# Graph kernel: every second partial count is added by VectorE straight from PSUM

### What is the reference?

```python
e = leaky_relu(a_src[src] + a_dst[dst])        # layer 0, 8 heads
m = segment_max(e, dst); ex = exp(e - m[dst])
out = segment_sum(ex / segment_sum(ex, dst)[dst] * h[src], dst)
...
h = edge_feats                                  # layer 1
for W in (W_mlp1, W_mlp2, W_mlp3):
    h = SILU_2MOM * silu(h @ W / sqrt(W.shape[0]))
...
summed = segment_sum(x[src], dst)               # layer 3
```

### Which lines change?

For odd pairs ScalarE's copy is left out: VectorE reads the 125x626 f32 counts in PSUM as an operand of its add. Even pairs go as before. TensorE, before it writes a set of banks again, waits for ScalarE's copy of an even pair or for VectorE's add of an odd pair.

```diff
+def through_act(n):
+    return n % 2 == 0
+
+def pairs_through_act(n):
+    return (n + 1) // 2
...
+        def count_psum(n):
+            return PS[:NP, 2 * (n % 3):2 * (n % 3) + 2, :].rearrange("p a n -> p (a n)")[:, 0:HALF]
...
-                if n >= 3:
-                    pe.wait_ge(s_cnt_left, n - 2)
+                if n >= 3 and through_act(n - 3):
+                    pe.wait_ge(s_cnt_left, pairs_through_act(n - 2))
+                elif n >= 3:
+                    pe.wait_ge(s_cnt_flushed, n - 2)
...
-            pe.wait_ge(s_cnt_left, NPAIR)
+            pe.wait_ge(s_cnt_flushed, NPAIR)
...
-                psv = PS[:NP, 2 * (n % 3):2 * (n % 3) + 2, :].rearrange("p a n -> p (a n)")[:, 0:HALF]
-                A(cnt_ev[:, n % 3, :], psv, ACT.Copy).then_inc(s_cnt_left, 1)
+                A(cnt_ev[:, n % 3, :], count_psum(n), ACT.Copy).then_inc(s_cnt_left, 1)
...
             for n in range(NPAIR):
-                counts_out(n)
+                if through_act(n):
+                    counts_out(n)
...
             def flush_counts(n, word):
-                dve.wait_ge(s_cnt_left, n + 1)
+                if through_act(n):
+                    dve.wait_ge(s_cnt_left, pairs_through_act(n + 1))
+                else:
+                    dve.wait_ge(s_cnt_ps, n + 1)
...
-                v.tensor_tensor(dstv, cnt_ev[:, n % 3, :], dstv, ALU.add).then_inc(s_cnt_flushed, 1)
+                counts = cnt_ev[:, n % 3, :] if through_act(n) else count_psum(n)
+                v.tensor_tensor(dstv, counts, dstv, ALU.add).then_inc(s_cnt_flushed, 1)
```

### Where does the old version spend its time?

How to read it: one execution, slowest core, us unless ns; L and a number is a source line. 1 busy time by engine, 2 the same in 40 slices (tenths; PEclk the granted TensorE clock), 3 DMA queues, 4 the chain that set the end, 5 groups by cost and what they waited for, 6 DMA issues and landing times.

```text
span 1660.9 us, 24154 instructions
## 1 busy us (share of the span) xinstructions
PE 1450.7 (87%) x7829; PEld 789.2 (48%) x7829; DVE 1307.3 (79%) x2042; ACT 732.7 (44%) x1577; POOL 494.1 (30%) x492
## 2 busy tenths in 40 slices
PE   2988998457888784899999999889999999999997
PEld 1465445313433332766666666755444444444443
DVE  8786999997999998599999998798577556631232
ACT  1285665357556554555555554450344333402000
POOL 1788888710010012176666663000000000011000
PEclk9989998778999997799999999989999999999999
DMA  4201000144121111276666666002011202120000
GB/s 139 50 6 9 7 7 6 37 125 118 58 66 41 53 39 57 84 209 191 197 193 188 195 193 117 1 1 73 4 51 59 67 26 76 51 76 1 13 19 30
DMA packets 66713, 121.71 MB, mean 73 GB/s; under 512 B 12641, under 2 KB 31187, under 8 KB 66526
## 3 DMA queue, kind: packets, MB, share of 16 engines
q0 software_dynamic: 23232, 59.37, 14.6%
q1 hardware_dynamic: 41976, 57.57, 10.7%
q10 hardware_dynamic: 1446, 4.03, 0.7%
HBM read 105.52 MB, written 15.22 MB: 73 GB/s over the span
## 4 chain that ended last, share of the span: by engine, by line
PE 39%; DVE 22%; issue 17%; POOL 14%; DVEq 4%; DMA 2%; ACT 2%; POOLq 0%; ACTq 0%
PE PS L1205 19%; POOL recs L653 14%; DVE arena L1884 6%; PE PS L1271 5%; PE PS L1170 5%; DVE arena L2023 4%; DVE arena L1880 3%; PE PS L1256 2%; PE PS L1267 2%; DVE arena L2015 2%; DVEq L2033 1%; DVEq L2023 1%; PE PS L1132 1%; DVE arena L2014 1%; DVE cnt_d L1665 1%
## 5 line engine op out<-in xcount | busy, mean ns | idle before, releaser
L1205 PE MATMUL PS<-arena 128*125 128x512 f32 x640 | 275.0, 592 | 0.0
L653 POOL DMA_INDIRECT recs<-arena x170 | 242.3, 1426 | 89.9 <-issue 89.3
L1539 ACT ACTIVATE arena<-arena,gslot 128x32 f32<-128x32 f32 x832 | 182.0, 307 | 145.4 <-DVE arena L2006 145.3
L705 POOL DMA_INDIRECT arena<-xup,gidx x208 | 197.5, 950 | 114.2 <-issue 49.0
L998 PE MATMUL PS<-arena 125*128 125x512 f32 (+1 forms) x480 | 190.5, 535 | 44.0 <-DVE arena L1884 43.9
L1081 PE MATMUL PS<-arena 128*32 128x128 f32 (+1 forms) x3328 | 218.7, 305 | 8.2 <-DVE arena L2015 2.2
L1081 PEld LDWEIGHTS PS<-arena 128*32 128x32 f32 x3328 | 169.5, 109 | 108.3 <-ACT arena L1539 55.4
L2015 DVE TENSOR_TENSOR arena<-PS,arena 128x768 f32<-128x768 f32 x208 | 195.3, 939 | 0.0
L1205 PEld LDWEIGHTS PS<-arena 128*125 128x125 f32 x640 | 120.1, 188 | 154.6 <-issue 154.1
L998 PEld LDWEIGHTS PS<-arena 125*128 125x128 f32 x480 | 86.0, 191 | 148.4 <-issue 78.0
L712 POOL CAST arena<-cnt_s 125x1250 f32<-125x1250 uint16 x10 | 12.5, 1302 | 468.9 <-PE PS L1205 468.9
(11 more groups left out here) (330 smaller groups left out, 2132.7 us busy)
## 6 DMA issues: line engine op xcount, KB each, us to landing
arena<-in_spline_wT SPq DMA_DIRECT2D x16, 1024.0 KB, 5.3
arena<-uv_rows SPq DMA_DIRECT2D x14, 610.4 KB
arena<-h_rows SPq DMA_DIRECT2D x26, 256.0 KB, 4.1
h_rows<-arena SPq DMA_DIRECT2D x24, 256.0 KB, 2.8
arena<-xup,gidx POOLq DMA_INDIRECT x208, 4.2
recs<-arena POOLq DMA_INDIRECT x170
xup<-arena SPq DMA_DIRECT2D x10, 250.0 KB
out<-x_sb SPq DMA_DIRECT2D x10, 250.0 KB
```

What stands on the lines that cost most here:

```text
L653: pool.indirect_dma_start(out=recs, out_offset=bass.IndirectOffsetOnAxis(pos[:, c:c + 1], 0), in_=rec[:, c, :], in_offset=None).then_inc(s ...
L705: pool.indirect_dma_start(out=ring[:, m, :], out_offset=None, in_=xup, in_offset=bass.IndirectOffsetOnAxis(gidx[:, par, m:m + 1], 0))\
L1205: return t.matmul(PS[:NP, y2_bank(half, b), :], lhs[:, (k * HB + b) * NP:(k * HB + b + 1) * NP], w[:, k * D:(k + 1) * D], start=(first and ...
L1539: ins = A(sel4[:, s, y * DB:(y + 1) * DB], eq4[:, m // 4, s * DB:(s + 1) * DB], ACT.Copy, scale=gslot[:, par, c + R_Y + y:c + R_Y + y + 1])
```

### How long did it take before?

| What | Value |
|---|---|
| measured, median of 3 | 1673.36 us |
| profiled execution | 1662.79 us |
| its span | 1660.9 us |
| VectorE busy, whole span | 1307.3 us, 79% |
| ScalarE busy, whole span | 732.7 us, 44% |
| counts stage, 180 to 200 us: VectorE busy | 19.98 of 20 us |
| same stretch: TensorE, ScalarE, GpSimd busy | 18.75, 12.08, 16.34 us |
| ScalarE's copy of one pair (L1372) | 104 times, 692 ns each |
| VectorE's add of one pair (L1814) | 104 times, 474 ns each |

### Faster or slower?

The kernel now needs 1.0% more time.

The changed kernel takes 1684.31 us (median of 10 runs, 1681.79 to 1687.42). The kernel before, in 10 runs, takes 1666.71 us (1660.81 to 1673.47). The ratio is 1.0102, 95% interval 1.0081 to 1.0124: 17.6 us slower. The first three runs of the kernel before, with their median of 1673.36, lay 6.7 us above that longer series. The profiled executions took 1662.79 and 1685.72 us, 22.9 apart, so single traces show a little more than the medians.

The account below looks back on a forecast made before the run. The prediction took VectorE to set the pace in the counts stage: 16.4 us of longer adds less 1.1 us of slack gave 15.3 us more, for 1688 us, between 1680 and 1694; slower by over 0.5%: 91%.

Parts of the forecast that it names:

- VectorE paces the counts stage: Counts stage, 148 to 273 us: VectorE idles only 6.0 us, so ScalarE's removed copies lie off the path.
- the longer add: VectorE's odd adds in the counts stage: about 791 ns with the f32 PSUM operand instead of 475, 316 ns more each.
- The new wait of TensorE: TensorE's wait for the add of pair n-3 costs nothing; that add precedes pair n's one-hots, for which it waits anyway.
- The stage's growth, 16.4 us: Counts stage on VectorE: 316 ns more for each of 52 odd pairs, 16.4 us.
- The slack of 1.1 us: Before the heads: softmax terms end at 397.33 us, heads begin at 398.42, so about 1.1 us of VectorE's delay is absorbed.
- the MLP slips by less than VectorE: The MLP, waiting for four maxima, starts later, but by less than VectorE's delay, as it had waited for scattered records.
- A lower granted clock behind the longer wait: TensorE after its longer wait: a lower granted clock, or a shorter queue, could add a microsecond or two.

### Why was the prediction right, and which term was too small?

**VectorE paces the counts stage: right.** It was predicted that VectorE is full there and that ScalarE's copies are off the path. From 160 to 260 us VectorE is busy 99.64 of 100 us before and 99.87 after. With ScalarE's copies put back and only VectorE's operand changed, the kernel took 1682.17 us, against 1684.31 with the whole change and 1665.54 to 1666.71 without it. Halving ScalarE's work in the stage was worth nothing.

**The main cause, the longer add: right.** It was predicted that an add with the f32 operand takes 791 ns instead of 475. It took 792. Each of the 52 odd adds is 0.32 us longer on the engine that sets the pace. With GpSimd's scatters left out of the stage in both kernels, the one with the longer adds was still 17.3 us slower (1677.87 against 1660.60 us), of 17.6 with them. The reason is the f32 operand and not PSUM: with ScalarE writing f32 copies of the odd pairs into SBUF, and VectorE adding those, the add took 800 ns. Whether its four bytes or the mix with uint16 is what costs, no run separates. The Trainium skill, "VectorE: DVE Perf Modes", section "The perf-mode tier table", gives `tensor_tensor` twice the rate with bf16 in SBUF, and the plain rate with fp32 in SBUF and with any PSUM operand. The trace agrees in which adds are fast: 475 ns for the 16-bit one (here uint16), against 800 and 792.

**The new wait of TensorE costs nothing: right.** In the changed kernel TensorE's matmuls of the stage wait for one-hots, as before, and not for adds; its granted clock is 1.00 from 160 to 260 us in both.

**The stage's growth, 16.4 us: too small. This is the term that was mis-sized.** The prediction multiplied 52 adds by 316 ns and took all other VectorE instructions as unchanged. From the first to the last add, the stage grew by 21.2 us, from 124.5 to 145.7. With GpSimd's scatters left out of the stage, the kernel before runs it in 122.5 us and the changed one in 136.5, so 14.0 us come from the longer adds. That is less than 52 x 0.32, as VectorE's idle before its adds fell by about 1.8 us (7.7 to 5.9) and the last add lies outside the count from start to start; some 0.5 us are not accounted for.

The other 7.2 us come with the scatters: they cost the kernel before 2.0 us (124.5 - 122.5) and the changed one 9.2 (145.7 - 136.5). The largest part is in the source one-hots, which took 419 ns on average instead of 391; their busy time rose by 5.5 us, from 71.0 to 76.5. In the timeline the two one-hots of a pair make one row, a couple. Couples were stretched from 0.67 us by about 0.18 where a scatter ended 0.40 us or more after they had begun: 48 of 96 in the changed kernel, 12 of 95 in the one before, and none once the scatters were left out. Couples that met the end of a scatter within their first 0.20 us kept their 0.67 us.

The runs fit a resource shared by VectorE and GpSimd that an add with both operands in SBUF uses and an add from PSUM does not. From 160 to 260 us a scatter took 1.37 us on average where all adds were 16-bit from SBUF (82.02 us for 60). Where every second add was f32 from SBUF it took 2.14 (87.82 for 41), and where every second one read PSUM 1.24 (80.50 for 65). Scatters that ran beside one 16-bit add and one add with an f32 operand took 1.97 us with that operand in SBUF (23 scatters) and 1.25 us with it in PSUM (11). The Trainium skill, "SBUF — State Buffer", section "Who interferes with whom", says so as a rule: a VectorE instruction with two SBUF inputs contends with a GpSimd instruction that reads SBUF, one with a single SBUF input outside the two-port modes does not, and a `tensor_scalar` such as the one-hot can be in a two-port mode. The trace agrees with who contends. The section also says that the second one blocks until the first has finished; here a couple of one-hots lost 0.18 us beside scatters of 1.2 us, and only where the scatter ended 0.40 us or later in them, so the measurement shows a shorter hold.

**The slack of 1.1 us: right.** The softmax terms end 20.15 us later and the heads begin 19.17 us later, so 1.0 us was absorbed. It was also forecast that the MLP slips by less than VectorE, since before the change it waited for the scattered records and after it for four maxima. It slipped by 14.2 us: in the kernel before its first transpose began at 345.33 us, 6.1 us after the four maxima were done (339.22), when the records arrived; in the changed kernel it began right behind the four maxima, which ended at 359.36 us, 14.0 us later than the earlier start.

**The time: within the range, partly by luck.** 1688 was forecast from a base of 1673.36 and a growth of 15.3 us (the sum is 1688.7). The changed kernel takes 1684.31. A longer series puts the base at 1666.71, 6.7 us lower, and the measured growth is 17.6. So the two errors, base too high and growth too small, partly cancel. The growth of the median is also smaller than the heads' delay of 19.2 us in the traces, and without the scatters the two kernels are still 17.3 us apart: that the scatters' part reaches the end is not shown by the medians.

**Left open.** The profiled executions differ by 22.9 us and the medians by 17.6. The heads begin 19.2 us later and by the end of the program it is 23.0. In the kernel that keeps ScalarE's copies but adds odd pairs from PSUM the softmax terms end within 0.2 us of the changed kernel's, yet its span is 3.8 us shorter. So a few microseconds vary from execution to execution behind this stage; what varies was not traced. A lower granted clock behind the longer wait, which was held possible, does not show in the means of the two profiled executions: 0.950 before, 0.952 after. Why VectorE waits for TensorE in the maxima for 2.2 us in the kernel before and for 4.2 in the changed one, both without the scatters, is open as well.

### What carries over to other kernels?

Before work is moved from one engine to another, find the engine that is full in that stage: here ScalarE's 692 ns copy let the full VectorE add in 475 ns instead of 792, and so paid for itself. A conversion to 16 bits on an engine with time to spare is worth keeping when it halves the operand that the busy engine reads. And when GpSimd issues indirect DMAs beside VectorE, count the operands that VectorE reads from SBUF: both engines' times moved here, and which one was on the path decided the total.

### What was not expected of the hardware?

- Nearly the same add, 800 ns with its f32 operand in SBUF and 792 with it in PSUM, had very different effects beside GpSimd's scatters. From SBUF a scatter took 2.14 us, the last one started 50.0 us later (388.6 against 338.6 us) and the kernel took 1715.25 us; from PSUM a scatter took 1.24 to 1.26 us and the kernel 1682.17 to 1684.31 us. What the f32 copies cost end to end was set by GpSimd's delay and not by VectorE's, whose stage was 8.3 us shorter than with PSUM (137.4 against 145.7).
- An untouched instruction became slower when another engine's work moved against it in time. Of the couples of source one-hots right behind an add from PSUM 23 of 24 were long, and of those behind a 16-bit add in the same kernel 25 of 48, against 11 of 72 in the kernel before. Why the scatters' ends fall where they do was not tested.
